# Mixture-of-experts tower: rows weighted as they leave and summed per token by an accumulating scatter

### What is the reference?

```python
# h: token embedding of x (8, 3, 512, 192) -> (8, 512, 192), then 12-head attention, residual, layernorm
def ffn(x, gate_w, w13, w2, norm_w):          # N=4096 tokens, D=192, E=8, TOP_K=2, H=512, cap=1280
    probs = softmax(xf @ gate_w.T)
    top_p, top_i = top_k(probs, 2)
    w = top_p / sum(top_p)
    pos = position of each (token, pick) within its expert, in order
    keep = pos < cap
    buf[expert, pos] = x of that token                        # picks over the capacity are dropped
    z = 2 * buf; z = z * rsqrt(mean(z*z) + 1e-6) * norm_w
    g, u = split(z @ w13.T)
    y = buf + (silu(g) * u) @ w2.T
    out[token] = sum over its 2 picks of keep * w * y[its slot]
h = layernorm(h + attention(h))
h = layernorm(h + ffn(h))
```

### What was edited?

- Each slot's row holds its weight and its token's number ahead of the values (194 elements instead of 193); GpSimd makes the weights of a batch before it scatters the batch's rows, with powers instead of ScalarE's exponential.
- After a batch's scatters GpSimd multiplies the normed rows by one plus the kept weights, and these shares, not the plain rows, are saved to DRAM in token order, as the first term of each token's sum.
- ScalarE and VectorE weight an expert's output rows as they take them from PSUM. GpSimd scatters them by token with addition at the destination. At each new expert it first waits for all earlier scatters. Slots that nobody fills point at 512 spare rows.
- The fill of the DRAM for the picks (8 transfers), the experts' stage's reading of all saved rows, the 32 multiplications and the weights there are gone.
- At the end one row per token is loaded; VectorE takes mean and variance with its statistics instructions, and ScalarE makes only the last scaling. The eight batches go through in runs of 2, 2, 2, 1 and 1.

```diff
-ROW = D + 1
+WEIGHT_AT, TOKEN_AT, VALUES_AT = 0, 1, 2
+ROW = VALUES_AT + D
+NOBODY = 4 * P
...
     buf = nc.dram_tensor("slot_rows", (SLOTS, ROW), F32).ap()
-    ybuf = nc.dram_tensor("pick_out", (TOKENS * TOPK, D), F32).ap()
-    h1d = nc.dram_tensor("h1_rows", (BATCHES, P, TILES * D), F32).ap()
+    sums = nc.dram_tensor("token_sums", (TOKENS + NOBODY, D), F32).ap()
...
             def save_h1(j):
-                sp.wait_ge(h1_in, j + 1)
-                sp.dma_start(h1d[bass.ds(j, 1)].rearrange("a p n -> (a p) n"),
-                             h1[:, :, :].rearrange("p t d -> p (t d)")).then_inc(h1_saved, 16)
+                sp.wait_ge(hk_in, j + 2)
+                sp.dma_start(sums[0:TOKENS, :].rearrange("(i t p) d -> i p t d", i=BATCHES, p=P)[bass.ds(j, 1)]
+                             .rearrange("a p t d -> (a p) t d"), hk[:, :, :]).then_inc(h1_saved, 16)
...
             save_h1(BATCHES - 2)
             save_h1(BATCHES - 1)
-            sp.wait_ge(h1_saved, (BATCHES + 1) * 16)
...
+            def weights(j):
+                at = j * WEIGHT_STEPS
+                pool.wait_ge(picks_in, j + 1)
+                nc.gpsimd.tensor_tensor(odds[:, :], euler[:, :], gap[:, :], ALU.pow).then_inc(weight_step, 1)
...
+                nc.gpsimd.tensor_scalar(total[:, :], odds[:, :], 1.0, None, ALU.add).then_inc(weight_step, 1)
...
+                nc.gpsimd.tensor_tensor(total[:, :], total[:, :], minus[:, :], ALU.pow).then_inc(weight_step, 1)
...
+                nc.gpsimd.tensor_copy(z[:, :, 0, WEIGHT_AT], total[:, :])
+                nc.gpsimd.tensor_tensor(z[:, :, 1, WEIGHT_AT], odds[:, :], total[:, :], ALU.mult).then_inc(weight_step, 1)
...
+            def begin(j):
...
+                nc.gpsimd.tensor_tensor(share[:, :, :], z[:, :, :, WEIGHT_AT], kept[:, :, :], ALU.mult).then_inc(weight_step, 1)
...
+                nc.gpsimd.tensor_tensor(total[:, :], share[:, :, 0], share[:, :, 1], ALU.add).then_inc(weight_step, 1)
...
+                nc.gpsimd.tensor_scalar(total[:, :], total[:, :], 1.0, None, ALU.add).then_inc(weight_step, 1)
...
+                pool.wait_ge(h1_saved, j * 16 + 16)
+                for t in range(TILES):
+                    last = nc.gpsimd.tensor_scalar(hk[:, t, :], h1[:, t, :], total[:, t:t + 1], 1.0, ALU.mult, ALU.mult)
+                last.then_inc(hk_in, 1)
...
             def scatter(j):
+                weights(j)
                 pool.wait_ge(z_in, j + 1)
                 # eight indirect transfers of 128 rows to the slots
+                begin(j)
                 pool.wait_ge(scattered, (j + 1) * 16 * TILES * TOPK)
                 pool.sem_inc(z_free, 1)
...
-                if first and m == 4:
-                    sp.dma_start(h1_all[:, :, :].rearrange("p (i t) d -> p i (t d)", t=TILES),
-                                 h1d.rearrange("i p n -> p i n")).then_inc(h1_got, 16)
...
         def leave(ep, m):       # ScalarE
-                nc.scalar.activation(rest[s][:, :], psY[s][:, D:2 * D], ACT.Copy).then_inc(rest_in, 1)
+                nc.scalar.activation(rest[s][:, :], psY[s][:, D:2 * D], ACT.Copy,
+                                     scale=zin[m % NG][:, s, WEIGHT_AT:WEIGHT_AT + 1]).then_inc(rest_in, 1)
...
         def leave(ep, m):       # VectorE
-                nc.vector.tensor_tensor(ysb[m % 2][:, s, :], psY[s][:, 0:D], rest[s][:, :], ALU.add).then_inc(y_in, 1)
+                nc.vector.scalar_tensor_tensor(out=ysb[m % 2][:, s, :], in0=psY[s][:, 0:D],
+                                               scalar=zin[m % NG][:, s, WEIGHT_AT:WEIGHT_AT + 1], in1=rest[s][:, :],
+                                               op0=ALU.mult, op1=ALU.add).then_inc(y_in, 1)
...
         def write(ep, m):       # GpSimd
-            pool.wait_ge(y_in, 2 * (ep * PG + m) + 4)
+            if m in (0, NG) and not (isinstance(ep, int) and ep == 0 and m == 0):
+                for s in range(2):
+                    pool.wait_ge(y_out[s], 32 * (NG * ep + (m + 1 - s) // 2))
             for s in range(2):
+                pool.wait_ge(y_in, 2 * (ep * PG + m) + s + 3)
                 nc.gpsimd.indirect_dma_start(
-                    out=ybuf, out_offset=bass.IndirectOffsetOnAxis(ap=zin[m % NG][:, s, 0:1].bitcast(U32), axis=0),
-                    in_=ysb[m % 2][:, s, :], in_offset=None, bounds_check=TOKENS * TOPK - 1,
-                    oob_is_err=False).then_inc(y_out[m % 2], 16)
+                    out=sums, out_offset=bass.IndirectOffsetOnAxis(ap=zin[m % NG][:, s, TOKEN_AT:TOKEN_AT + 1].bitcast(U32),
+                                                                   axis=0),
+                    in_=ysb[m % 2][:, s, :], in_offset=None, bounds_check=TOKENS + NOBODY - 1,
+                    oob_is_err=True, compute_op=ALU.add).then_inc(y_out[m % 2], 16)
...
-        pool.wait_ge(h1_got, 16)
-        pool.wait_ge(weight_step, 6)
-        for t in range(NT):
-            last = nc.gpsimd.tensor_scalar(h1_all[:, t, :], h1_all[:, t, :], keepw[:, t:t + 1], 1.0, ALU.mult, ALU.mult)
-        last.then_inc(kept_h1, 1)
...
+        def moments(first, end):       # VectorE, at the end
+            for b in range(first, end):
+                dve.wait_ge(got[b], 16)
                 for m in range(TILES):
+                    last = nc.vector.bn_stats(stats[:, b, m, :], f[:, b, m, :])
+                last.then_inc(stats_in, 1)
+            dve.wait_ge(stats_in, end)
+            # bn_aggr for each tile, then mv_in
...
+        for n, run in enumerate(RUNS):
+            moments(*run)
+            if n:
+                shifts(n - 1, *RUNS[n - 1])
+        shifts(len(RUNS) - 1, *RUNS[-1])
```

More of the change, by code:

```diff
@@ L52 @@
 RING_F = 7
-SLOT_FILLS, PICK_FILLS = 4, 8
-FILLS = SLOT_FILLS + PICK_FILLS
+SLOT_FILLS = 4
+FILLS = SLOT_FILLS + 1
 WPIECES = 9
@@ L195, in build @@
         w2_first = flat[:, 6 * HID:6 * HID + HID // P * D].rearrange("p (c n) -> p c n", n=D)
-        later = flat[:, 7 * HID + HID // 2:7 * HID + HID // 2 + EARLY_F * TILES * TOPK * D]
-        firsts = (nws, w13_first, w2_first, later)
+        firsts = (nws, w13_first, w2_first)
         sem = lambda name: keep.enter_context(nc.semaphore(name))
@@ L200, in build @@
         scattered, attended = sem("scattered"), sem("attended")
[L204 to L209, removed]
+        attention = tok_attention(nc, x, fband, wtok, wqkv, wproj, gate, nw, w13, w2, consts, buf, sums, cst, early,
+                                  firsts, keep, first_in, h1_saved, scattered, attended)
+        rest = experts(nc, w13, w2, buf, sums, out, cst, firsts, keep, first_in, h1_saved, scattered, attended)
         block = keep.enter_context(nc.Block())
@@ L282, in tok_attention @@
         ix8 = sb("ix8", [P, TILES, 8], U32)
+        gap = sb("gap", [P, TILES])
+        kept = sb("kept", [P, TILES, TOPK])
+        odds = sb("odds", [P, TILES])
+        total = sb("total", [P, TILES])
+        euler = sb("euler", [P, TILES])
+        minus = sb("minus", [P, TILES])
+        share = sb("share", [P, TILES, TOPK])
+        hk = sb("hk", [P, TILES, D])
         idx = sb("idx", [P, TILES * TOPK])
@@ L415, in sync @@
             sp.wait_ge(fills, 3)
-            rows = buf.rearrange("(p s) d -> p (s d)", p=P)
-            n = SLOTS // P // SLOT_FILLS * ROW
+            rows = buf.rearrange("(j s p) d -> j p s d", j=SLOT_FILLS, p=P)
             for j in range(SLOT_FILLS):
[L419 to L425, removed]
+                sp.dma_start(rows[j], free_rows).then_inc(filled, 16)
+            sp.dma_start(sums[TOKENS:TOKENS + NOBODY, :].rearrange("(q p) d -> p q d", p=P),
+                         osb[:, :, :].rearrange("p q s -> p (q s)")[:, 0:NOBODY // P * D].rearrange("p (q d) -> p q d", d=D)
+                         ).then_inc(filled, 16)
             def load_x(bt, c):
@@ L477, in attention @@
                 spread_maxima(i, 1)
+                if not is_first(i) and not is_last(i):
+                    save_h1(i - 1)
                 if bt is not None:
@@ L612, in scaled @@
                     for t in range(TILES):
-                        nc.vector.tensor_scalar(z[:, t, :, 1:ROW], h1[:, t, :].unsqueeze(1).to_broadcast([P, TOPK, D]),
+                        nc.vector.tensor_scalar(z[:, t, :, VALUES_AT:ROW], h1[:, t, :].unsqueeze(1).to_broadcast([P, TOPK, D]),
                                                 rz[:, t:t + 1], 2.0, ALU.mult, ALU.mult)
-                    step(nc.vector.tensor_scalar(z[:, :, :, 0].bitcast(U32),
+                    step(nc.vector.tensor_scalar(z[:, :, :, TOKEN_AT].bitcast(U32),
                                                  dst[:, :].rearrange("p (t k) -> p t k", k=TOPK), 0.0, None, ALU.add))
                     after_step()
-                    step(nc.vector.tensor_scalar(dst[:, :], dst[:, :], float(SEQ * TOPK), None, ALU.add))
+                    step(nc.vector.tensor_scalar(dst[:, :], dst[:, :], float(SEQ), None, ALU.add))
                 def picked():
@@ L666, in placed @@
```

(121 more changed lines are left out.)

52 lines of the change are left out of this document (29 added, 23 removed).

### What did one profiled run look like?

How to read it: one execution, slowest core, us unless ns; L and a number is a source line. 1 busy time by engine, 2 the same in 40 slices (tenths; PEclk the granted TensorE clock), 3 DMA queues, 4 the chain that set the end, 5 groups by cost and what they waited for, 6 DMA issues and landing times.

```text
span 1471.3 us, 23645 instructions
## 1 busy us (share of the span) xinstructions
PE 1312.0 (89%) x8352; PEld 1084.7 (74%) x8352; DVE 922.3 (63%) x1614; ACT 810.8 (55%) x1262; POOL 211.3 (14%) x244
## 2 busy tenths in 40 slices
PE   7989999999999999999999999986729998999970
PEld 7978848866884886688578668833329998999970
DVE  7337646844874585497558448647736675667646
ACT  6535565457446645744754574271516664666637
POOL 0000000020020002002000200200231363223323
PEclk9989989999999999999999999997858999999985
DMA  8731012012111201211120120011217323332126
GB/s 339 291 52 27 23 27 54 12 44 51 39 43 24 54 11 43 49 41 43 26 53 11 43 50 26 22 28 39 79 46 250 105 91 119 114 104 61 46 69 221
DMA packets 66803, 105.54 MB, mean 72 GB/s; under 512 B 24689, under 2 KB 45279, under 8 KB 65202
## 3 DMA queue, kind: packets, MB, share of 16 engines
q1 hardware_dynamic: 58770, 91.06, 20.0%
q0 software_dynamic: 6912, 12.63, 2.5%
q10 hardware_dynamic: 1056, 1.00, 0.3%
HBM read 52.46 MB, written 34.68 MB: 59 GB/s over the span
## 4 chain that ended last, share of the span: by engine, by line
PE 71%; DVE 12%; ACT 8%; issue 5%; POOL 2%; DMA 1%; DVEq 0%; ACTq 0%; SPq 0%; POOLq 0%
PE tokacc L967 32%; PE psG L1372 12%; PE side L1111 5%; ACT pr L909 4%; PE psY L1382 4%; PE pair L1074 3%; PE pair L1124 3%; PE tokacc L1046 3%; DVE mx L700 3%; DVE den L555 2%; PE psY L1386 2%; PE psT L1357 2%; PE pair L1006 2%; DVE early L508 2%; PE pair L1061 1%
## 5 line engine op out<-in xcount | busy, mean ns | idle before, releaser
L967 PE MATMUL tokacc<-wk,early 128*128 128x192 f32 x3456 | 598.1, 331 | 11.8 <-ACT early L836 10.3
L967 PEld LDWEIGHTS tokacc<-wk,early 128*128 128x128 f32 x3456 | 561.5, 191 | 48.5 <-issue 34.5
L700 DVE TENSOR_REDUCE mx<-pair 128x2 f32<-128x1024 f32 x168 | 198.1, 1219 | 68.8 <-PE pair L1074 65.5
L909 ACT ACTIVATE pr<-pair 128x1024 f32<-128x1024 f32 x192 | 184.5, 1042 | 79.2 <-PE pair L1124 79.1
L825 ACT ACTIVATE early<-early,fb 128x1024 int32<-128x1024 f32 x96 | 109.8, 1145 | 164.3 <-PE tokacc L967 159.1
L508 DVE SCALAR_TENSOR_TENSOR early<-early,fb 128x1024 f32<-128x1024 f32 x96 | 122.8, 1279 | 115.5 <-ACT early L825 114.8
L1372 PE MATMUL psG<-zz,w13h 128*128 128x256 f32 x960 | 171.6, 287 | 0.0
L836 ACT ACTIVATE early<-early 128x1024 f32<-128x1024 f32 x112 | 113.6, 1014 | 60.5 <-DVE early L525 60.4
L1372 PEld LDWEIGHTS psG<-zz,w13h 128*128 128x128 f32 x960 | 139.1, 193 | 0.0
L1372 PE MATMUL psG<-zz,w13l 128*128 128x256 f32 x640 | 129.4, 284 | 0.0
L1616 POOL DMA_INDIRECT pick_out<-ysb,zin x80 | 87.5, 1094 | 224.0 <-DVE ysb L1537 209.8
(11 more groups left out here) (160 smaller groups left out, 1543.9 us busy)
## 6 DMA issues: line engine op xcount, KB each, us to landing
early<-in_x SPq DMA_DIRECT2D x16, 512.0 KB, 3.7
slot_rows<-pr SPq DMA_DIRECT2D x4, 1930.0 KB, 16.4
zin<-slot_rows SPq DMA_DIRECT2D x40, 193.0 KB, 2.4
pick_out<-osb SPq DMA_DIRECT2D x8, 768.0 KB, 19.1
early<-in_w SPq DMA_DIRECT2D x4, 1536.0 KB, 6.9
w13r<-in_w SPq DMA_DIRECT2D x4, 1536.0 KB, 6.6
wk<-in_wtok SPq DMA_DIRECT2D x9, 576.0 KB, 9.6
qx<-high SPq DMA_DIRECT2D x160, 32.0 KB, 1.9
```

Of the source, the lines that this page charges most:

```text
L700: nc.vector.tensor_reduce(mx[x][:, t, k:k + n + 1:n], p[:, :, :], AX.X, ALU.max, negate=True).then_inc(left[place(i, unit(i, ("a", u)))[0] ...
L909: nc.scalar.activation(pr[:, n % 2, 2 * j:2 * j + 2, :], p[:, :, :], ACT.Exp, scale=HD ** -0.5).then_inc(left[place(i, u)[0]], 1)
L967: last = nc.tensor.matmul(tokacc[:, t, 0:D], feat[:, slot % RING_F, m * SEQ + t * P:m * SEQ + (t + 1) * P], wk[:, kt, :], start=(slot == 0 ...
```

### How long did it take before?

| | |
|---|---|
| median of 3 runs | 1472.37 us |
| the profiled execution | 1473.14 us, span 1471.3 us |
| TensorE matmul busy | 1312.0 us, 89% of the span |
| VectorE, ScalarE, GpSimd busy | 922.3, 810.8, 211.3 us |
| attention stage, to the last scatter's landing | to about 1101 us |
| experts' groups | about 1104 to 1427 us |
| last additions and layer norm | from there to 1471.3 us |
| DMA | 105.54 MB, 66803 packets |

### What was predicted before the run?

TensorE was taken to bound the experts' stage, other engines mattering where they hold up a buffer or after the last group. 1472.4 - 10 (end) - 7 (multiplications) + 3.5 (kept share) gave about 1459 us, range 1449 to 1469.

### What happened to the run time?

New time over old: 0.989, so faster.

The kernel after took 1455.91 us (median of 6 runs, 1451.83 to 1457.96) against 1472.60 us before (6 runs): 16.7 us less, ratio 0.989 (a gain of 1.1%), 95% interval 0.9866 to 0.9913. The time lies in the range that was given and 3 us under the predicted 1459.

What follows compares the result with a forecast made beforehand.

Steps and rivals of the forecast that it cites:

- The end, before the addition's cost: From the first load's issue to the span's end: 42 us before, 30 us forecast, 12 saved.
- the first load: At the end, from its issue until the first load lands: put at 4.7 us.
- the moments of two runs and the power: At the end, VectorE's statistics with small aggregates, and the power, before the final passes: some 6 us.
- The final passes: At the end, ScalarE's eight final passes, its only remaining work there: 14.5 us.
- the last store: At the kernel's end, the closing term of the 30 us sum: 5 us.
- The addition in the scatters: At the end, an accumulating write should land later than a plain one: 2 us of the 12 saved allowed back.
- The 32 multiplications on GpSimd: Experts' stage: 16.39 us in one piece hold back scatters and so TensorE; moving them to the attention stage saves 7 us.
- The last batch's kept share ahead of the experts' first loads: Before the experts' stage: SyncE waits for this share before loading the first rows, TensorE idles; 3 to 4 us added.
- its four multiplications: In the last batch's kept share, before the experts' first loads: four multiplications estimated at 0.51 us each.
- the new small steps on GpSimd in the attention stage: Attention stage: GpSimd is mostly idle, so the new weights and shares there should cost nothing.
- The strongest way to the other side: Experts' stage: adding scatters landing slower than 7.7 us pace TensorE; at 10 us a group 92 us added, about 1551; slower 0.09.

### Why was the prediction right?

The forecast was 1459 us, in the range 1449 to 1469; the kernel took 1455.91 us against 1472.60, 16.7 us less, on the side that was forecast with 0.86. It added up a gain at the end, a gain in the experts' stage and a loss before it, and all three came. The step that was mis-sized is the end: 10 us were forecast for it, net of the scatters' addition, and 12.2 were measured (14.2 us gained from the first load's issue on, 2.0 us lost ahead of it). That the whole came out some 3 us off is in part luck, as errors inside the terms cancel.

The main cause is the end of the kernel. In the profiled executions the stretch from the first load of the results to the end of the span fell from 41.9 to 27.8 us, 14.2 of the 15.7 us that separate the two spans. ScalarE's work in it fell from 29.3 to 14.1 us, as it makes one pass over each batch and not two. The scatter's addition takes the eight weighted additions a batch off VectorE, this leaves VectorE room for the statistics, and they spare ScalarE its square pass. Neither half does it alone. With the statistics swapped in and the additions left on VectorE, the kernel before became slower, 1479.3 against 1473.9 us: VectorE then needed 4.2 us a batch, more than ScalarE's 3.5. With only one pick's rows loaded and added, and both passes left on ScalarE, the stretch was still 38.5 us. With the square pass put back into the new kernel the stretch was 35.9 us, 8.1 us longer, and the kernel took 1465.4 us. With twice the bytes loaded in the new kernel it was 33.4 us, 5.6 us longer, and the kernel took 1460.9 us. These two prices hold for the new kernel, each put back alone; they need not add up to the gain. What the grouping of the batches in runs of 2, 2, 2, 1 and 1 is worth was not tried.

- The end, before the addition's cost: forecast 30 us, measured 27.8. Until ScalarE starts 10.7 us passed, as forecast, but by luck: the first load was put at 4.7 us, the time that it took before with twice the bytes, and VectorE started 3.2 us after the issue; the moments of two runs and the power were put at 6 us and took 7.4. The final passes took 14.1 us, forecast 14.5. The term that makes the difference is the last store, put at 5 us: 3.0 us passed from ScalarE's last pass to the end. The store lands 2.6 us after its issue in both kernels; what went are 1.9 us that the kernel before spends after that landing, which no step of the forecast foresaw.
- The addition in the scatters: forecast 2 us at the end and nothing before. With the addition left out of the new kernel, from the last matmul to the first load's issue 4.5 us passed instead of 7.3, so it costs 2.8 us, and the kernel took 1453.0 us, 2.9 less. In the kernel before the same stretch was 5.3 us; there the last four scatters began 0.8 us ahead of the last matmul's end, and in the new kernel, where each half of a group is scattered as soon as it is ready, 1.8 us ahead. In the groups the addition cost nothing: 312.8 us from first transposes to last matmul with it and without it.
- The 32 multiplications on GpSimd: forecast 7 us, measured 6.8 in the experts' stage (319.6 to 312.8 us). In the kernel before, with these multiplications spread over eight groups and nothing else changed, the stage took 312.5 us and the kernel 1466.0 instead of 1473.8 us. The piece of 16.39 us held back the scatters of two groups, the row buffers came free late, and TensorE waited 4.38 us; then it worked at a granted clock of 0.50 (1.2 GHz) for some 5 us, and the group took 10.2 us instead of 7.7.
- The last batch's kept share ahead of the experts' first loads: forecast 3 to 4 us, and the first transposes came 3.2 us later, but only part of this is the share. From the last scatter to the first load passed 3.4 us instead of 1.5, so the share costs 1.9 us; its four multiplications took 1.63 us where 2.05 were estimated. The last scatter was issued 0.8 us later, and 0.5 us were added behind the load's issue. Of the 0.8 us no run says how much belongs to the new small steps on GpSimd in the attention stage: that they cost nothing there holds to within a microsecond, and the start of the experts' stage differs by more than that between executions (1099.5 to 1105.9 us in the profiled ones of the kernel before and the three variants of it, whose attention stage is the same).
- The strongest way to the other side, a scatter with addition that takes longer to land than a group's 7.7 us, did not come about: from the start of the last scatter's issue to its landing passed 3.5 us, against 2.3 us for the plain one, and the stage took 312.8 us with either.

### What carries over to other kernels?

- Before work is moved off the engine that paces a stretch, add up what the receiving engine has in that stretch: here the swap of a square pass for statistics lost 5.3 us while VectorE still had the additions, and once it had them no more, the square pass put back cost 8.1. Changes that gain together can be worth nothing, or less, one by one.
- A long piece of work in the queue that also frees buffers can hold up the engine that waits for them, even if its own engine is mostly idle. With five row buffers and 7.7 us a group, 16.4 us in one piece cost 7 us, and in pieces of 2 us nothing that the stage's time shows (312.5 us). Where between the two the limit lies was not tried.
- For the step from plain to adding scatters the Trainium skill ("DMA: Bandwidth & Descriptors", "Rules for kernel authors") says that an accumulate reads its destination and writes it later, so that an earlier transfer to the same bytes must have landed first. Here GpSimd waits at every new expert; no run leaves these waits out, so none shows an addition lost. The experts' stage with these waits took 312.8 us, and the kernel before without them, its multiplications spread, 312.5 us, so the waits cost next to nothing.

### What did the runs show of the hardware that was not expected?

- GpSimd takes longer to issue an indirect scatter with addition: 1614 ns in the mean against 1020 ns without, the same 80 transfers. At the end, where four are issued back to back, this is on the path.
- The loads at the end come unevenly from one execution to the next. ScalarE's start came 10.7 us after the first load's issue in the new kernel and 9.4 us with plain scatters, but with adding scatters and the square pass put back the shift that it waits for was ready after 9.6 us. In the first of these VectorE waited 1.35 us for the second run's rows, in the third 0.17 us. Why was not tried.
- From ScalarE's last pass to the end of the span pass 4.9 us in the kernel before and 5.0 us in its three variants (multiplications spread, one pick loaded, statistics alone), but 3.0 us in the new kernel and 3.1 us in it with plain scatters or with the square pass put back (3.5 us with twice the bytes). In the first four a single packet of the instruction queue moves about 1.2 us before the span's end, when the last store has landed already; the four traces of the new kernel and its variants have none there. Whether the end waits for this packet was not tried, so the cause of the 1.9 us stays open.
- The attention stage differs between executions by more than the change moves it: from 300 to 500 us the granted clock was 0.97 in the profiled executions of both kernels, and 1.00 in that of the kernel with twice the bytes, whose profiled time was 1454.61 us where its median was 1460.91. Stretches were therefore compared inside the traces, and whole times by medians.
